# Weighing the expert choices on VectorE behind the route, and dropping a marker instruction

## The chip, the cores and the metric

The kernel runs on one core of a Trainium2 chip. The core has TensorE for matrix products (PE, with its weight loads PEld), VectorE (DVE), ScalarE (ACT), GpSimd (POOL) and SyncE (SP), whose instruction queue here issues all transfers between the chip's memory and the on-chip buffer. Each engine works through its own list of instructions in order; they are tied together by semaphores. The metric is the device time of one execution in microseconds; the median of several runs counts.

## The reference, cut to what matters

Two transformer blocks run on `x` of shape (4, 1024, 128), batch by batch. Block 0 is a retention layer followed by a mixture of experts; block 1 is softmax attention followed by a feed-forward layer on weights and activations rounded to four bits. The change is about the mixture of experts:

```
h = x @ Wm + bm
t = h.reshape(bs * L_ * H, HD)              # 8 small vectors of 16 a row
logits = t @ expert_emb                     # 16 experts each
w = softmax(logits)
topw, topi = top_k(w, 2)
hmid = gelu(einsum('td,edi->tei', t, W1) + b1)   # all 16 experts are computed
eo = einsum('tei,eio->teo', hmid, W2) + b2
comb = (eo at topi * topw).sum over the two chosen
out = comb @ Wo + bo
```

The kernel computes all experts and multiplies by a weight that is zero for those that were not chosen. The *route* finds, for each small vector, the exponentials, their sum and a one-hot of the best and of the second best expert. The *weighing* makes the weights of it: (one-hot 1 + one-hot 2) times the exponentials times 1/sum.

## The kernel before, in words

The program is written by hand, engine by engine; nothing reorders it, so the order of the source is the order on each engine. Five stages follow each other: start-up, retention, routing, experts, then attention with the feed-forward layer of the batch before woven into it.

In the routing stage each of the four batches (index `b`) is worked in two groups (index `g`) of 512 rows. Per batch these steps follow each other:

- VectorE normalises the rows (`norm_group`, L327), TensorE turns them, ScalarE scales and shifts them (L340), TensorE multiplies by `Wm` (L1208), and ScalarE writes `tT` (L918). TensorE then computes the logits (L1215).
- VectorE splits `tT` into three bf16 parts (`split_vectors`, which calls `split`, L355 to L358: a cast, a subtraction, a cast and a subtraction for each group). SyncE stores the parts in memory (L620) and, once they have landed, reads them back in a spread layout with twelve transfers (L625).
- VectorE runs the route on the logits (`route_groups`, L387 to L429: thirteen steps, each for both groups; the last is the reciprocal L429). ScalarE computes the exponentials beside it (L925).
- GpSimd does the weighing (`weigh_groups`): the sum of the two one-hots (L437), times the exponentials (L441), times 1/sum (L447), each step for both groups. The result is `w`.
- TensorE turns `w` (L1223), ScalarE copies it (L930), and SyncE stores it in memory (L632).

VectorE's own order is: split of batch 0, then for each batch `b` the rows of batch `b + 1` normalised, the route of `b`, the split of `b + 1`. SyncE's order is: parts of batch 0, weights of batch 0, parts of batch 1, the first wide copy (`widen(0, 0)`, L640: sixteen transfers of 256 KB each, which spread one weight row over the partitions of an expert), then weights of `b` and parts of `b + 1` in turn, the last weights, and the second wide copy. A split waits until the parts of the batch before have been stored (`e_parts_out`), since it writes the same buffer.

TensorE starts the experts (L1252) once all weights have been turned and copied and all spread transfers have landed.

Throughout the kernel a helper `apart` (L306) issues an instruction that does nothing but count up a semaphore `kept_apart` that nobody waits for. It stands in front of many instructions on VectorE, ScalarE and GpSimd, and the waits written before it sit on that counting instruction and not on the one that does the work. In the traces it is `EVENT_SEMAPHORE` at L306, on `DVEq`, `ACTq` or `POOLq`.

Of the kernel before, what the change touches and what calls it, by code (L numbers as in the profile page):

```python
# [14 lines left out]
ALU = mybir.AluOpType  # L15
# [10 lines left out]
NG = TB // GT  # L26
# [45 lines left out]
def block_model_kernel(nc, io, out):  # L72
    ctx = ExitStack()
    with ctx:
# [191 lines left out]
        stats_ready = sem("stats_ready")  # L266
        kept_apart = sem("kept_apart")
        var_ready = sem("var_ready")
# [34 lines left out]

        def apart(eng):

            eng.sem_inc(kept_apart, 1)  # L306

        def rstd_of_batch(pool, phase, b):

            n = phase * B + b  # L310
            cols = ds(b * TB, TB)
            pool.wait_ge(stats_ready, n + 1)
            apart(pool)
            pool.tensor_tensor(rstd[:, cols], meanvar[:, cols, 1], eps[:, :], ALU.add).then_inc(var_ready, 1)
            pool.wait_ge(var_ready, n + 1)
            apart(pool)
            pool.tensor_tensor(rstd[:, cols], rstd[:, cols], minus_half[:, :], ALU.pow).then_inc(rstd_ready, 1)
# [18 lines left out]
        def modulate_group(act, sg, b, g, layer, shift, scale, frm):  # L336

            act.wait_ge(sg["xnT"], ONE + NG * b + g + 1)
            apart(act)
            act.activation(hT[:, g, :], bank(frm), ACT.Identity, scale=mod_cols[:, layer, scale, ds(b, 1)],  # L340
                           bias=mod_cols[:, layer, shift, ds(b, 1)]).then_inc(sg["hT"], 1)

        def keep_stats(dve, sg, b):

            dve.wait_ge(sg["mv"], ONE + TB * b + TB)
            apart(dve)
            dve.tensor_copy(meanvar[:, ds(TB * b, TB), :], tile_meanvar[:, :, :]).then_inc(stats_ready, 1)
# [83 lines left out]

        def weigh_groups(pool, b):

            R = [{k: v[:, g, :] for k, v in route.items()} for g in range(NG)]
            for g in range(NG):
                pool.wait_ge(e_route[g], ROUTE_STEPS * (b + 1))
                pool.tensor_tensor(R[g]["one2"], R[g]["one1"], R[g]["one2"], ALU.add).then_inc(e["both"], 1)  # L437
            for g in range(NG):
                pool.wait_ge(e["both"], ONE + NG * b + g + 1)
                pool.wait_ge(e["exp"], ONE + NG * b + g + 1)  # L440
                pool.tensor_tensor(R[g]["one2"], R[g]["one2"], R[g]["e"], ALU.mult).then_inc(e["of_both"], 1)  # L441
            for g in range(NG):
                pool.wait_ge(e["of_both"], ONE + NG * b + g + 1)

                pool.wait_ge(e["wT"], ONE + NG * b)
                pool.wait_ge(e["w1_rows"], ONE + 16 * 10)
                pool.tensor_tensor(R[g]["w"].rearrange("p (n e) -> p n e", e=NE), R[g]["one2"].rearrange("p (n e) -> p n e", e=NE),  # L447
                                   small["inv"][:, g, :].unsqueeze(2).broadcast_to([P, GT * GH, NE]), ALU.mult).then_inc(e["w"], 1)
# [41 lines left out]
        def add_group(dve, sg, frm, n, b, g, layer, row):  # L490

            group = ds(TB * b + GT * g, GT)
            gates = mod_rows[:, ds(layer * B + b, 1), row, :].broadcast_to([P, GT, D])
            dve.tensor_tensor(delta_g[:, :, :], frm.rearrange("p (k d) -> p k d", k=GT), gates, ALU.mult).then_inc(sg["delta"], 1)
            dve.wait_ge(sg["delta"], ONE + n + 1)
            dve.tensor_tensor(x[:, group, :], x[:, group, :], delta_g[:, :, :], ALU.add).then_inc(sg["x"], 1)
            dve.wait_ge(sg["x"], ONE + n + 1)
            apart(dve)

        def measure_group(dve, sg, n, b, g):  # L500

            for k in range(GT):
                dve.bn_stats(tile_stats[:, GT * g + k, :], x[:, ds(TB * b + GT * g + k, 1), :]).then_inc(sg["bn"], 1)
            dve.wait_ge(sg["bn"], ONE + GT * n + GT)
            apart(dve)
# [220 lines left out]
        def _(pool):  # L726
# [81 lines left out]
            def feed_rows(b):  # L808
                pool.wait_ge(rstd_ready, 3 * B + b + 1)

                pool.wait_ge(h["rows_step"], ONE + QUANT_STEPS * TB * b)
                for g in range(NG):
                    group = ds(TB * b + GT * g, GT)
                    scale, shift = (mod_rows[:, ds(B + b, 1), row, :].broadcast_to([P, GT, D]) for row in (2, 1))
                    by_tile = rows[:, g, :].rearrange("p (k d) -> p k d", k=GT)
                    mean = meanvar[:, group, 0:1].broadcast_to([P, GT, D])
                    deviation = rstd[:, group].unsqueeze(2).broadcast_to([P, GT, D])
                    for step, (to, in0, in1, op) in enumerate((
                            (rows_x[:, g, :, :], x[:, group, :], mean, ALU.subtract),
                            (rows_x[:, g, :, :], rows_x[:, g, :, :], deviation, ALU.mult),  # L820
                            (by_tile, rows_x[:, g, :, :], scale, ALU.mult),
                            (by_tile, by_tile, shift, ALU.add))):

                        if step:
                            pool.wait_ge(f["xn"], ONE + 3 * (NG * b + g) + step)
                        apart(pool)
                        pool.tensor_tensor(to, in0, in1, op).then_inc(f["xn"] if step < 3 else f["rows"], 1)
# [19 lines left out]
        def _(act):  # L847
# [119 lines left out]
            def attention_batch(b, first, next_b):  # L967

                def take_y(n, p, half):

                    act.wait_ge(a["pv"], ONE + TB * n + GT * half + GT)
                    apart(act)
                    act.activation(yT[:, ds(p, 1), half * GW:(half + 1) * GW].rearrange("p o t -> p (o t)"), bank(6),
                                   ACT.Copy).then_inc(a["y"], 1)
# [631 lines left out]
        def _(dve):  # L1606
# [44 lines left out]
            def retention(b, next_b):  # L1651
# [17 lines left out]
                for step in range(TB + 5):  # L1669
# [28 lines left out]
                    if 0 <= t5:  # L1698

                        dve.wait_ge(r["x"], ONE + n + 1)  # L1700
                        apart(dve)
                        dve.bn_stats(tile_stats[:, t5, :], x[:, ds(TB * b + t5, 1), :]).then_inc(r["bn"], 1)
# [8 lines left out]
                    if 0 <= t5:  # L1711
                        dve.wait_ge(r["bn"], ONE + n + 1)
                        apart(dve)
                        dve.bn_aggr(tile_meanvar[:, t5, :], tile_stats[:, t5, :]).then_inc(r["mv"], 1)
# [40 lines left out]
            def chunk(b, c2, before):  # L1755
# [7 lines left out]
                dve.wait_ge(e[f"wide{c2}1"], ONE + 8 * HD * b + 8 * HD)  # L1763
                apart(dve)
                for j in range(4, GH):
# [15 lines left out]
            def attention_batch(b, first, next_b):  # L1781

                def masked_max(n, step, hh, prev):
# [5 lines left out]
                    elif prev:  # L1789
                        dve.wait_ge(a["pT"], turned(n - 1, step + TB - 2, hh, 1))  # L1790
                    apart(dve)
                    dve.tensor_tensor_reduce(out=probs[:, 2 * (step % 2) + hh, 0:w],  # L1792
# [10 lines left out]
                def pair(n, p, parity, prev, next_turn, tile):  # L1803
                    for step in range(TB):
# [7 lines left out]
                        if not first and not prev and step < NG:  # L1812
                            apart(dve)
                            measure_group(dve, a, NG * (b - 1) + step, b - 1, step)
# [58 lines left out]
                def scale_rows_tile(m, t):  # L1873
                    dve.wait_ge(f["rows"], ONE + NG * b)
                    apart(dve)
                    row_chain.at(ONE + QUANT_STEPS * m)
                    quantise_scale(dve, row_chain, rows_tile(t), D)

                def quantise_rows_tile(m, t):
                    apart(dve)  # L1880
# [3 lines left out]
                    apart(dve)  # L1884

                def update_tile(m, t):
                    dve.wait_ge(h["out"], ONE + m + 1)
                    apart(dve)
# [3 lines left out]
                    apart(dve)  # L1892
                    x_tile = x[:, ds(TB * (b - 1) + t, 1), :].rearrange("p o d -> p (o d)")
# [195 lines left out]
```

## Time and profile before

| what | value |
|---|---|
| median of 3 runs | 2015.61 us (2013.37 to 2015.62) |
| profiled execution: its own time, its span | 2015.48 us, 2013.4 us |
| busy over the span | PE 90%, VectorE 64%, ScalarE 53%, GpSimd 14% |
| start-up, 0 to 48 us | PE busy 26.70 us, VectorE 24.36 us |
| retention, 48 to 248 us | PE 174.06, VectorE 144.08, GpSimd 96.93 |
| routing, 248 to 373.4 us | VectorE 99.74 of 125.40 us, PE 42.57, GpSimd 35.62; transfers 82% |
| experts, 373.4 to 690 us | PE 306.81 of 316.60 us |
| attention, 690 to 1931 us | PE 1219.97 of 1241 us |
| tail, 1931 to 2013.4 us | VectorE 62.31 of 82.40 us, PE 49.24 |

The stage rows are busy times of an engine in a stretch of the one profiled execution. Where an engine is busy for nearly the whole stretch (TensorE in experts and attention), the stretch is as long as that engine's work. In routing none is: VectorE has the most work, and the transfers have the next most.

The chain of work that ended last (followed back from the end of the program) goes to TensorE for 72% of the span, to what the page calls issue for 11%, and to VectorE for 7%.

### The profile page before, as it was taken

The page shows a single profiled execution, that of the slowest core. Times are in us where ns is not written, and L with a number is a line of the kernel's source. Part 1 is how long each engine was busy: PE and PEld are TensorE (multiplying, and loading weights), DVE is VectorE, ACT ScalarE, POOL GpSimd, SP SyncE. Part 2 cuts the span into 40 slices and gives each one's busy share as a digit, 9 for nine tenths or more (in the row PEclk, how much of TensorE's full clock was granted, in tenths as well). Part 3 has the DMA queues.
Part 4 walks back from the last instruction along what each step waited for, and adds up shares of the span by engine and source line. Part 5 has one row for each costly group of instructions (what it writes and reads, how often), then busy time and mean ns, then how long its engine had stood idle before and what let it go on. Part 6 is the DMA issues. An engine that isn't in the chain of part 4 may idle for free.

```text
span 2013.4 us, 36339 instructions
## 1 busy us (share of the span) xinstructions
PE 1819.3 (90%) x13137; PEld 1104.8 (55%) x13137; DVE 1286.5 (64%) x3168; ACT 1074.7 (53%) x2212; POOL 280.4 (14%) x341
## 2 busy tenths in 40 slices
PE   5888752699999899999999999899999999999976
PEld 3555531122222266666766666676666676667664
DVE  5777787333433455556577677567767757677768
ACT  2333321588888566566366566445656536566621
POOL 2444513100000001011111001120010120001110
PEclk8999965799999899999999999999999999999996
DMA  3000059978998100101000100101001010010100
GB/s 113 1 1 1 1 101 143 146 88 105 113 114 98 34 16 16 30 16 30 16 16 16 27 20 16 26 16 31 16 16 30 16 26 16 18 28 16 30 12 21
DMA packets 79198, 80.41 MB, mean 40 GB/s; under 512 B 5945, under 2 KB 59709, under 8 KB 78894
## 3 DMA queue, kind: packets, MB, share of 16 engines
q1 hardware_dynamic: 79021, 78.09, 24.3%
q8 instruction: 108, 1.77, 0.4%
q14 instruction: 69, 0.56, 0.1%
HBM read 70.06 MB, written 7.60 MB: 39 GB/s over the span
## 4 chain that ended last, share of the span: by engine, by line
PE 72%; issue 11%; DVE 7%; POOL 4%; ACT 3%; DMA 2%; SPq 1%; POOLq 0%; DVEq 0%; PEldq 0%; ACTq 0%
PE banks L1417 16%; PE banks L1377 16%; PE banks L1393 14%; PE banks L1342 6%; PE banks L1252 5%; PE banks L1261 4%; PE banks L1345 3%; PE banks L1530 3%; ACT arena L946 2%; DMA parts_dram<-arena 2%; PE banks L1284 1%; POOL arena L779 1%; PE banks L1500 1%; PE banks L1489 1%; PE banks L1485 1%
## 5 line engine op out<-in xcount | busy, mean ns | idle before, releaser
L1792 DVE CUSTOM_DVE_ANT_0 arena<-banks,mod_rows 128x640 f32<-128x640 f32 (+7 forms) x512 | 368.6, 755 | 136.5 <-PE banks L1377 120.8
L990 ACT ACTIVATE arena<-arena 128x640 f32<-128x640 f32 (+7 forms) x512 | 392.5, 770 | 64.5 <-DVE arena L1792 60.7
L1417 PE MATMUL banks<-const,arena 128*128 128x128 f32 x2304 | 363.7, 285 | 1.8 <-DVE arena L539 0.5
L1377 PE MATMUL banks<-arena 64*128 64x512 f32 (+3 forms) x1536 | 338.6, 519 | 5.8 <-DVE arena L1792 5.1
L1417 PEld LDWEIGHTS banks<-const,arena 128*128 128x128 f32 x2304 | 246.3, 141 | 158.4 <-issue 149.8
L537 ACT ACTIVATE arena<-banks 128x512 f32<-128x512 f32 (+3 forms) x384 | 174.5, 489 | 276.5 <-PE banks L1417 276.5
L1393 PE MATMUL banks<-arena 128*64 128x128 f32 x4608 | 309.2, 279 | 1.8 <-DVE arena L539 1.5
L946 ACT ACTIVATE arena<-banks 128x1024 f32<-128x1024 f32 x256 | 248.1, 1021 | 48.8 <-PE banks L1252 47.6
L1393 PEld LDWEIGHTS banks<-arena 128*64 128x64 f32 x4608 | 247.4, 137 | 43.7 <-issue 40.8
L539 DVE COPY arena<-banks 128x512 f32<-128x512 f32 (+3 forms) x384 | 201.8, 553 | 103.6 <-PE banks L1417 99.8
L806 POOL TENSOR_TENSOR arena<-arena,mod_rows 128x256 f32<-128x256 f32 x128 | 90.2, 738 | 1061.0 <-issue 672.1
L1377 PEld LDWEIGHTS banks<-arena 64*128 64x128 f32 x1536 | 151.4, 185 | 134.3 <-issue 99.4
L1748 DVE SCALAR_TENSOR_TENSOR arena<-banks,const,arena 128x512 f32<-128x512 f32 x128 | 95.8, 749 | 198.8 <-PE banks L1261 198.4
L1252 PE MATMUL banks<-arena 99*128 99x512 bf16 x512 | 142.0, 387 | 4.8 <-PEq L1242 1.9
L559 DVE COPY arena<-banks 128x512 f32<-128x512 f32 x96 | 66.3, 691 | 112.2 <-PE banks L1342 78.0
L1261 PE MATMUL banks<-arena 128*32 128x512 f32 x1024 | 137.3, 608 | 0.6 <-ACT arena L946 0.6
L1342 PE MATMUL banks<-arena 128*128 128x512 f32 x256 | 122.2, 603 | 3.3 <-issue 2.2
L1252 PEld LDWEIGHTS banks<-arena 99*128 99x128 bf16 x512 | 34.1, 98 | 146.5 <-ACT arena L946 133.1
L990 ACT ACTIVATION_READ_ACCUMULATOR arena<-arena 128x1 f32 x512 | 97.4, 190 | 0.0
L557 ACT ACTIVATE arena<-banks 128x512 f32<-128x512 f32 x96 | 57.1, 595 | 56.8 <-PE banks L1342 52.2
L1223 PE MATMUL banks<-const,arena 128*128 128x128 f32 x32 | 8.7, 435 | 68.0 <-POOL arena L447 68.0
L1342 PEld LDWEIGHTS banks<-arena 128*128 128x128 f32 x256 | 45.9, 198 | 38.2 <-issue 35.5
(199 smaller groups left out, 2009.1 us busy)
## 6 DMA issues: line engine op xcount, KB each, us to landing
arena<-wT_dram SPq DMA_DIRECT2D x128, 256.0 KB, 18.8
mod_rows<-inv_dram SPq DMA_DIRECT2D x64, 256.0 KB, 4.3
arena<-in_qkv SPq DMA_DIRECT2D x34, 192.0 KB, 4.2
arena<-parts_dram SPq DMA_DIRECT2D x48, 128.0 KB, 5.8
parts_dram<-arena SPq DMA_DIRECT2D x8, 384.0 KB, 9.4
x<-in_x SPq DMA_DIRECT2D x4, 512.0 KB, 9.0
wT_dram<-arena SPq DMA_DIRECT2D x8, 256.0 KB, 5.4
arena<-in_r_const SPq DMA_DIRECT2D x1, 1536.0 KB, 6.8
```

The costliest lines, as they stand in the source:

```text
L537: eng.activation(to, frm, ACT.Copy).then_inc(a["t0_sb"], 1)
L539: eng.tensor_copy(to, frm).then_inc(a["t1_sb"], 1)
L946: act.activation(hidden[:, u, :], banks[:, 2 * (u % 2):2 * (u % 2) + 2, :].rearrange("p n t -> p (n t)"), ACT.Gelu).then_inc(e["gelu"], 1)
L990: act.activation(row, row, ACT.Exp, bias=neg_max[:, u:u + 1], scale=-1.0, accum_out=denom[:, parity, u:u + 1]).then_inc(a["exp"], 1)
L1252: last = pe.matmul(bank(2 * (u % 2) + n), w1_stack[0:KST, pair * P:(pair + 1) * P], stack_flat[0:KST, ds(cj, 1), :].rearrange("k o t -> k ...
L1261: last = pe.matmul(bank(4 + half)[32 * n:32 * n + 32, :], w2_pairs[:, 4 * half + n, :], hidden[:, 2 * half + n // 2, n % 2 * GW:(n % 2 + 1 ...
L1342: last = pe.matmul(bank(to), w_qkv[:, parity, which, :], hT[:, g, :], start=True, stop=True)
L1377: last = pe.matmul(bank(2 * hh + at // GW)[:, 0:w], q_pair[head, parity, i * P:(i + 1) * P], k_pair[head, parity, at:at + w], start=True, ...
L1393: last = pe.matmul(bank(6)[hh * AD:(hh + 1) * AD, i % GT * P:(i % GT + 1) * P], v_pair[:, parity, kk, hh * AD:(hh + 1) * AD], probsT[:, 2 ...
L1417: last = pe.transpose(bank(turn_bank(i, hh, q))[:, kk % GT * P:(kk % GT + 1) * P], probs[:, 2 * (i % 2) + hh, kk * P:(kk + 1) * P], ident)
L1748: dve.scalar_tensor_tensor(out=slot, in0=bank(4 + half), scalar=cst("b2")[:, half:half + 1], in1=slot, op0=ALU.add, op1=ALU.mult).then_inc ...
L1792: dve.tensor_tensor_reduce(out=probs[:, 2 * (step % 2) + hh, 0:w], in0=banks[:, 2 * hh:2 * hh + 2, :].rearrange("p n t -> p (n t)")[:, 0:w ...
```

## The change: what it does

Two things change.

`weigh_groups` is called on VectorE, directly behind `route_groups`, and no longer on GpSimd. Its three steps and their waits are the same.

All calls of `apart` go, and with them the semaphore. The waits written ahead of a call now belong to the instruction behind it; where that one has several waits, all but one sit on a waiting instruction ahead of it.

```diff
-        def apart(eng):
-
-            eng.sem_inc(kept_apart, 1)
...
             act.wait_ge(sg["xnT"], ONE + NG * b + g + 1)
-            apart(act)
             act.activation(hT[:, g, :], bank(frm), ACT.Identity, scale=mod_cols[:, layer, scale, ds(b, 1)],
...
-        def weigh_groups(pool, b):
+        def weigh_groups(dve, b):
...
             for g in range(NG):
-                pool.wait_ge(e_route[g], ROUTE_STEPS * (b + 1))
-                pool.tensor_tensor(R[g]["one2"], R[g]["one1"], R[g]["one2"], ALU.add).then_inc(e["both"], 1)
+                dve.wait_ge(e_route[g], ROUTE_STEPS * (b + 1))
+                dve.tensor_tensor(R[g]["one2"], R[g]["one1"], R[g]["one2"], ALU.add).then_inc(e["both"], 1)
...
             for b in range(0, B):
-                weigh_groups(pool, b)
-
-            for b in range(0, B):
                 rstd_of_batch(pool, 2, b)
...
                 route_groups(dve, b)
+                weigh_groups(dve, b)
                 split_vectors(b + 1)
             route_groups(dve, B - 1)
+            weigh_groups(dve, B - 1)
```

VectorE in the routing stage before, from the end of the route of batch 0 to the split of batch 1 (L429 is the reciprocal, L355 to L358 the split):

```order
L426 TENSOR_REDUCE arena<-arena 128x32 x2
L429 RECIPROCAL arena<-arena 128x32 x2
L355 CAST arena<-arena 128x512
L356 TENSOR_TENSOR arena<-arena 128x512
L357 CAST arena<-arena 128x512
L358 TENSOR_TENSOR arena<-arena 128x512
```

The same place after the change (line numbers have moved up: L420 is the reciprocal, L428, L432 and L438 the weighing, L346 to L349 the split):

```order
L417 TENSOR_REDUCE arena<-arena 128x32 x2
L420 RECIPROCAL arena<-arena 128x32 x2
L428 TENSOR_TENSOR arena<-arena 128x512 x2
L432 TENSOR_TENSOR arena<-arena 128x512 x2
L438 TENSOR_TENSOR arena<-arena 128x512 x2
L346 CAST arena<-arena 128x512
L347 TENSOR_TENSOR arena<-arena 128x512
L348 CAST arena<-arena 128x512
L349 TENSOR_TENSOR arena<-arena 128x512
```

Six instructions have come in between the route and the split, here and for batches 1 and 2.

VectorE before, from the end of the last batch's route to the first work of the experts (L1748 weighs the experts' outputs):

```order
L423 TENSOR_TENSOR arena<-const,arena 128x512 x2
L426 TENSOR_REDUCE arena<-arena 128x32 x2
L429 RECIPROCAL arena<-arena 128x32 x2
L1748 SCALAR_TENSOR_TENSOR arena<-banks,const,arena 128x512 x24
L494 TENSOR_TENSOR delta_g<-banks,mod_rows 128x512
```

The same place after the change (L1732 is now the first work of the experts):

```order
L417 TENSOR_REDUCE arena<-arena 128x32 x2
L420 RECIPROCAL arena<-arena 128x32 x2
L428 TENSOR_TENSOR arena<-arena 128x512 x2
L432 TENSOR_TENSOR arena<-arena 128x512 x2
L438 TENSOR_TENSOR arena<-arena 128x512 x2
L1732 SCALAR_TENSOR_TENSOR arena<-banks,const,arena 128x512 x24
```

The last weighing, whose result TensorE turns before the experts start, now stands on VectorE too; GpSimd's list has lost all 24 instructions of the weighing, and its statistics of routing are followed by those of attention.

## Rows read from the trace of the kernel before

**Rows 1.** Busy time in stretches: us, engines with counts, PEclk, DMA share, GB/s.
```profile
264.00:291.00 27.00, 7.97 (x37) 5.24 (x37) 26.72 (x44) 4.89 (x8) 8.93 (x6) 0.69 0.54 87
318.00:344.00 26.00, 11.28 (x36) 7.37 (x35) 16.34 (x33) 5.05 (x8) 6.95 (x6) 0.57 1.06 155
```

**Rows 2.** The chain of waits in routing: start us, length us, what.
```profile
318.40 25.36 DMA parts_dram<-arena
...
350.33 8.96 DMA parts_dram<-arena
...
364.40 8.20 DMA arena<-parts_dram
...
373.40 1.03 PE banks L1252 x2
```

**Rows 3.** SyncE's queue in order of time: start us, length us, line, transfer, count.
```profile
289.72 1.80 SPq L632 DMA_DIRECT2D wT_dram<-arena  x2
291.57 1.07 SPq L620 DMA_DIRECT2D parts_dram<-arena  x2
294.29 5.53 SPq L625 DMA_DIRECT2D arena<-parts_dram  x12
299.87 13.84 SPq L640 DMA_DIRECT2D arena<-wT_dram  x16
```

**Rows 4.** GpSimd in order of time, weighing of batches 0 and 3.
```profile
286.66 2.70 POOL L447 TENSOR_TENSOR arena<-arena 128x512 f32<-128x512 f32 x2
...
363.39 2.48 POOL L437 TENSOR_TENSOR arena<-arena 128x512 f32<-128x512 f32 x2 [22.38 <-DVE arena L429]
...
368.27 2.08 POOL L447 TENSOR_TENSOR arena<-arena 128x512 f32<-128x512 f32 x2
```

**Rows 5.** TensorE and ScalarE behind the weighing of batch 0, group 1.
```profile
289.41 1.12 PE L1223 MATMUL banks<-const,arena 128*128 128x128 f32 x4 [0.35 <-POOL arena L447]
290.56 0.60 ACT L930 ACTIVATE arena<-banks 128x512 f32<-128x512 f32 x1 [0.87 <-PE banks L1223]
```

**Rows 6.** VectorE in order of time: route steps, splits of batches 1 and 3.
```profile
274.03 1.28 DVE L414 TENSOR_TENSOR arena<-arena 128x512 f32<-128x512 f32 x2
275.23 1.28 DVE L417 TENSOR_TENSOR arena<-arena,const 128x512 f32<-128x512 f32 x2
...
280.49 0.36 DVE L355 CAST arena<-arena 128x512 bf16<-128x512 f32 x1
280.88 1.63 DVE L356 TENSOR_TENSOR arena<-arena 128x512 f32<-128x512 f32 x1
...
289.67 0.69 DVE L358 TENSOR_TENSOR arena<-arena 128x512 bf16<-128x512 f32 x1
...
343.85 0.43 DVE L355 CAST arena<-arena 128x512 bf16<-128x512 f32 x1 [9.66 <-DMA parts_dram<-arena]
344.31 0.69 DVE L356 TENSOR_TENSOR arena<-arena 128x512 f32<-128x512 f32 x1
...
348.60 1.29 DVE L387 TENSOR_REDUCE arena<-banks 128x32 f32<-128x512 f32 x2
```

**Rows 7.** The chain of waits, asked in stretches: first and last L306, one place whole.
```profile
24.40 0.02 POOLq L306
...
686.09 0.02 issue
...
686.84 0.02 DVEq L306
686.86 0.09 issue
...
1968.84 0.02 DVEq L306
```

**Rows 8.** Busy time at the ends of attention's batches 1 and 2.
```profile
1252.91:1292.72 39.81, 35.85 (x277) 24.28 (x278) 28.25 (x72) 20.00 (x47) 3.64 (x6) 0.91 0.08 20
1576.19:1612.19 36.00, 32.65 (x277) 22.48 (x278) 27.56 (x72) 20.12 (x47) 3.64 (x6) 1.00 0.09 21
```

More of the change, by code:

```diff
@@ L345, in keep_stats @@
             dve.wait_ge(sg["mv"], ONE + TB * b + TB)
-            apart(dve)
             dve.tensor_copy(meanvar[:, ds(TB * b, TB), :], tile_meanvar[:, :, :]).then_inc(stats_ready, 1)
@@ L430, in route_groups @@
             assert done == [ROUTE_STEPS] * NG
-        def weigh_groups(pool, b):
+        def weigh_groups(dve, b):
             R = [{k: v[:, g, :] for k, v in route.items()} for g in range(NG)]
             for g in range(NG):
-                pool.wait_ge(e_route[g], ROUTE_STEPS * (b + 1))
-                pool.tensor_tensor(R[g]["one2"], R[g]["one1"], R[g]["one2"], ALU.add).then_inc(e["both"], 1)
+                dve.wait_ge(e_route[g], ROUTE_STEPS * (b + 1))
+                dve.tensor_tensor(R[g]["one2"], R[g]["one1"], R[g]["one2"], ALU.add).then_inc(e["both"], 1)
             for g in range(NG):
-                pool.wait_ge(e["both"], ONE + NG * b + g + 1)
-                pool.wait_ge(e["exp"], ONE + NG * b + g + 1)
-                pool.tensor_tensor(R[g]["one2"], R[g]["one2"], R[g]["e"], ALU.mult).then_inc(e["of_both"], 1)
+                dve.wait_ge(e["both"], ONE + NG * b + g + 1)
+                dve.wait_ge(e["exp"], ONE + NG * b + g + 1)
+                dve.tensor_tensor(R[g]["one2"], R[g]["one2"], R[g]["e"], ALU.mult).then_inc(e["of_both"], 1)
             for g in range(NG):
[L443 to L447, printed above, removed]
+                dve.wait_ge(e["of_both"], ONE + NG * b + g + 1)
+                dve.wait_ge(e["wT"], ONE + NG * b)
+                dve.wait_ge(e["w1_rows"], ONE + 16 * 10)
+                dve.tensor_tensor(R[g]["w"].rearrange("p (n e) -> p n e", e=NE), R[g]["one2"].rearrange("p (n e) -> p n e", e=NE),
                                    small["inv"][:, g, :].unsqueeze(2).broadcast_to([P, GT * GH, NE]), ALU.mult).then_inc(e["w"], 1)
@@ L497, in add_group @@
             dve.wait_ge(sg["x"], ONE + n + 1)
-            apart(dve)
         def measure_group(dve, sg, n, b, g):
@@ L504, in measure_group @@
             dve.wait_ge(sg["bn"], ONE + GT * n + GT)
-            apart(dve)
             for k in range(GT):
@@ L1712, in retention @@
                         dve.wait_ge(r["bn"], ONE + n + 1)
-                        apart(dve)
                         dve.bn_aggr(tile_meanvar[:, t5, :], tile_stats[:, t5, :]).then_inc(r["mv"], 1)
@@ L1763, in chunk @@
                 dve.wait_ge(e[f"wide{c2}1"], ONE + 8 * HD * b + 8 * HD)
-                apart(dve)
                 for j in range(4, GH):
@@ L1812, in pair @@
                         if not first and not prev and step < NG:
-                            apart(dve)
                             measure_group(dve, a, NG * (b - 1) + step, b - 1, step)
@@ L1874, in scale_rows_tile @@
                     dve.wait_ge(f["rows"], ONE + NG * b)
-                    apart(dve)
                     row_chain.at(ONE + QUANT_STEPS * m)
@@ L1879, in quantise_rows_tile @@
                 def quantise_rows_tile(m, t):
-                    apart(dve)
                     quantise_magic(dve, row_chain, rows_tile(t), D)
@@ L1891, in update_tile @@
                     dve.wait_ge(h["delta"], ONE + m + 1)
-                    apart(dve)
                     x_tile = x[:, ds(TB * (b - 1) + t, 1), :].rearrange("p o d -> p (o d)")
```

9 lines of the change are left out of this document (removed).

## The prediction

> **What bounds the kernel now.** I began with the stage table. TensorE fills the experts and attention, so nothing that VectorE or GpSimd does there can shorten them by more than the few gaps that TensorE has. Routing is different: no engine fills it, and it is where the weighing lies. So the question is what sets the moment at which TensorE starts the experts, 373.40 us [rows 2].
>
> The chain of waits, read backwards from that moment, is a chain of transfers: the spread of batch 3 (8.20 us, landed at 372.60), before it the store of batch 3's parts (8.96 us), before it the store of batch 2's parts, which took 25.36 us from its issue at 318.40 [rows 2]. That store is as small as the others. It took so long since SyncE's queue had put sixteen wide copies of 256 KB ahead of it from 299.87 on [rows 3], and the transfer engines were busy without a break: share 1.06 between 318 and 344 us [rows 1]. VectorE stood for 9.66 us in front of the split of batch 3, waiting for that store [rows 6]. So from the spread of batch 1 on (issued from 294.29 [rows 3]) the transfers run back to back, and whatever starts that row of transfers earlier moves the start of the experts by as much.
>
> What held SyncE before 294.29 was the weighing. The weights of batch 0 are stored first (L632), in front of the parts of batch 1. GpSimd ended the weighing at 286.66 + 2.70 = 289.36 [rows 4], TensorE turned the second group until 290.53, ScalarE copied it until 291.16 [rows 5], and only then the second weight store went out and, at 291.57, the stores of the parts [rows 3]; 2.72 us later the first had landed and the spread began.
>
> **The weighing, step by step.** VectorE is busy 26.72 of 27 us in this stretch [rows 1], so six instructions more per batch are not hidden. Their price: pairs of tensor operations of the same shape start 1.20 us apart (274.03, 275.23 [rows 6]), one operation each 0.60 us. Six cost 3.6 us. These rows have two operands in the buffer, as the weighing has.
>
> Against that stands what GpSimd cost VectorE. The split of batch 3 ran alone: 343.85 to 348.60, 4.75 us. The split of batch 1 ran beside the weighing: 280.49 to 289.67 + 0.69 = 290.36, 9.87 us, its subtraction 1.63 instead of 0.69 us [rows 6]. So 5.1 us go and 3.6 us come: VectorE is 1.5 us earlier after each of the batches 0 and 1. For batch 2 nothing overlapped, and 3.6 us are added; VectorE then reaches the split of batch 3 at about 334.2 - 3.0 + 3.6 = 334.8 (334.2 is 343.85 - 9.66), still ahead of the store for which it waits. For batch 3 the weighing lasts 3.6 instead of 368.27 + 2.08 - 363.39 = 6.96 us [rows 4].
>
> The Trainium skill, "VectorE: DVE Perf Modes", section on the TRN2 errata, gives (N+151)/0.96 ns for such an operation, 0.69 us at 512 elements, which is what one row's duration shows; six of them by that figure make an estimate of 4.1 us, and the gain below would be 0.5 us smaller. The starts of the rows overlap by 0.08 us, and I go by them.
>
> Now SyncE after the change. The route of batch 0 ends at 280.49 as before. The second group's `w` is ready at 280.49 + 3.6 + 0.1 = 284.2; the first group's 0.6 us earlier, so TensorE turns group 0 from 283.6 to 284.7 and group 1 to 285.8 (1.12 us each), ScalarE's copy ends 0.63 us later at 286.4 [rows 5]. Before it was 291.16: 4.7 us earlier. The first store of parts follows at 286.8, if the parts are there: the split runs from 284.1, its first half is done at 286.5, its second at 288.9. The first lands 2.72 us after its issue, at 289.5, and the spread begins there; the second store, issued at 288.9, has until 292.3, when six spread transfers are out, which is enough for a landing like the first's. So 294.29 becomes about 289.6: **4.7 us**.
>
> From there the row of transfers is the same work in the same order. The store of batch 2's parts then lands at 343.76 - 4.7 = 339.1; VectorE has been waiting since 334.8, so 4.3 us of cover are left. The split, route and weighing of batch 3 end at 339.1 + 4.8 + 14.8 + 3.6 = 362.3 (14.8 is 348.60 to 363.39), and the last copy of weights at about 364.1; the spread of batch 3 lands at 372.60 - 4.7 = 367.9 and is still last. The experts start 4.7 us earlier. The bounds of this term: if VectorE's own 1.5 us were all that passes on, 1.5; if the last transfers stopped being last, the limit is the copy at 364.1, 8 us.
>
> **The markers.** They cost nothing where the engine is busy anyway. On the chain of waits each shows as 0.02 us for itself and 0.09 us until the next instruction starts, where a wait without one shows 0.02 us [rows 7]: 0.11 us saved. Asked in stretches, the chain names L306 26 times between 24.40 and 1968.84, 8 times on GpSimd's queue and 18 times on VectorE's or ScalarE's. I count the 18, 2.0 us, and the 8 as nothing, as GpSimd's own list is long there. Bounds: 0, and 26 x 0.11 = 2.9 us. The added waits on VectorE (`w` free, first rows loaded) are for things that were done long before.
>
> **The sum.** 2015.48 - 4.7 - 2.0 = 2008.8 for an execution like the profiled one, which lies 0.13 us below the median of 2015.61; so 2008.9 us. What a measurement of this kernel can tell from no change is about 0.2%, 4.0 us: faster is below 2011.6.
>
> **Rivals.**
>
> 1. *Only VectorE's own gain passes on.* If the store of parts takes longer in the new place, as the one at 350.33 did (8.96 us), or the second one holds the spread, the spread starts only as much earlier as the split ends, 1.5 us. Time: 2015.6 - 1.5 - 2.0 = 2012.1, no change. For it: two stores now lie closer to the weight stores. Against it: the transfers have nothing else to do at that moment (share 0.54 [rows 1]).
>
> 2. *The split stays slow.* If its slowness came from running straight behind the route and not from GpSimd, VectorE pays 3.6 us per batch and gets nothing back. It then reaches the split of batch 3 at 334.2 + 3 x 3.6 = 345.0, after the store landed: from this point (343.85) on it decides. The split there would also take 9.9 us and end at 354.9 instead of 348.6; SyncE stored those parts at 350.33, so the store moves by 354.9 - 350.3 = 4.6 us and with it the start of the experts. Time: 2015.6 + 4.6 - 2.0 = 2018.2, slower. Against it: the last subtraction of that split, at 289.67, right behind GpSimd's end at 289.36, took 0.69 us again [rows 4, 6]. The skill's page "SBUF — State Buffer", section "Who interferes with whom", says that a GpSimd operation and a VectorE operation that needs the second read port shut each other out; the long rows agree in kind, though 6.96 + 4.75 = 11.7 us one after the other would have lasted longer than the 9.9 us seen. It is one more reason to give this rival little.
>
> 3. *TensorE's clock.* Of the ends of two batches in attention with the same instructions, one lasted 39.81 us at a mean granted clock of 0.91, the other 36.00 us at 1.00 [rows 8]: after short idle times TensorE fell to 1.2 GHz in one and stayed at 2.4 GHz in the other. With everything earlier by some microseconds, the fall may come in neither, giving 2008.9 - 3.8 = 2005.1, or in both, giving 2012.7. Nothing in the trace says which, and the markers that go there make the idle times only a little shorter.
>
> **Chances.** My forecast, both terms as computed with one fall of the clock: 0.62 (its own range 2006.5 to 2011.3). Rival 1: 0.10. Rival 2: 0.04. Rival 3: neither 0.14, both 0.10. So faster by over 0.2%: 0.76; within: 0.20 (rival 1 and the clock falling in both); slower: 0.04. The range, to hold 8 in 10, reaches from the clock falling in neither to just past rival 1 and the double fall: 2004.8 to 2013.0.
>
> **What would show it.** The split of batch 1 at 4.75 us, starting 3.6 us after the reciprocal; the spread of batch 1 issued near 289.6 instead of 294.29, and the first wide copy by as much earlier; VectorE still waiting for a store ahead of the split of batch 3, for some 4 us; the experts starting near 368 (the markers before it take another half microsecond). Behind that, the stretches of experts and attention as long as before but for tenths at the ends of batches. Wrong it is if the start of the experts moves by under 3 us, if the split keeps 1.6 us rows, if VectorE no longer waits in front of the split of batch 3, or if the experts or attention change their length by over a microsecond other than through the clock.

## The result, and the profile after the change

The changed kernel takes 2004.7 us (median of six runs, 2000.15 to 2010.41) against 2012.81 us for the kernel before on the same chip. The ratio is 0.9957 with a 95% interval of 0.9936 to 0.9977: faster, by 8.7 us by the ratio (8.1 between the medians) where 6.7 were forecast. The time lies 0.1 us below the forecast range; part of that is that the kernel before was itself at 2012.81 us in these runs and not at the 2015.61 from which the forecast counts down. A second set of runs on another chip gave 0.9953 [0.9939, 0.9968]. The sum came out fairly near because two errors partly cancelled: one term was three times too small, the other about twice too large.

The profiled execution took 2006.37 us (span 2004.5), 9.1 us less than the one of before. On the page of the changed kernel VectorE has 24 instructions more and GpSimd 24 fewer, and no engine's share moves by more than a point or two:

```profile
span 2004.5 us, 35905 instructions
PE 1815.0 (91%) x13137; PEld 1095.4 (55%) x13137; DVE 1292.4 (64%) x3192; ACT 1069.0 (53%) x2212; POOL 250.4 (12%) x317
...
L1774 DVE CUSTOM_DVE_ANT_0 arena<-banks,mod_rows 128x640 f32<-128x640 f32 (+7 forms) x512 | 367.3, 755 | 104.7 <-PE banks L1361 100.4
...
L1361 PE MATMUL banks<-arena 64*128 64x512 f32 (+3 forms) x1536 | 333.8, 519 | 5.7 <-DVE arena L1774 5.0
```

The same two groups before the change, both attention's: VectorE's masked maximum over a row of scores, and TensorE's matmuls that make the scores.

```profile
L1792 DVE CUSTOM_DVE_ANT_0 arena<-banks,mod_rows 128x640 f32<-128x640 f32 (+7 forms) x512 | 368.6, 755 | 136.5 <-PE banks L1377 120.8
...
L1377 PE MATMUL banks<-arena 64*128 64x512 f32 (+3 forms) x1536 | 338.6, 519 | 5.8 <-DVE arena L1792 5.1
```

The same 1536 matmuls count 4.8 us less as busy time, and VectorE's idle time ahead of the maximum falls by 32 us. No term of the prediction spoke of these groups.

As far as the spread of batch 1, routing went as the prediction drew it. VectorE in the changed kernel (start, us, line and operation; what ended an idle time in brackets), from the weighing of batch 0 (L428 to L438) to the split of batch 1 (from L346) and the normalising behind it (L320), and then the start of the split of batch 3:

```profile
278.97 1.24 DVE L428 TENSOR_TENSOR arena<-arena 128x512 f32<-128x512 f32 x2
280.11 1.30 DVE L432 TENSOR_TENSOR arena<-arena 128x512 f32<-128x512 f32 x2
281.31 1.30 DVE L438 TENSOR_TENSOR arena<-arena 128x512 f32<-128x512 f32 x2
282.51 0.43 DVE L346 CAST arena<-arena 128x512 bf16<-128x512 f32 x1
282.98 0.69 DVE L347 TENSOR_TENSOR arena<-arena 128x512 f32<-128x512 f32 x1
...
287.27 2.14 DVE L320 TENSOR_SCALAR arena<-x,meanvar,rstd 128x128 f32<-128x128 f32 x8
...
340.00 0.43 DVE L346 CAST arena<-arena 128x512 bf16<-128x512 f32 x1 [7.02 <-DMA parts_dram<-arena]
```

The weighing takes 282.51 - 278.97 = 3.54 us (3.6 forecast), and the split of batch 1 takes 4.76 us (4.75 forecast) where [rows 6] had 9.87. SyncE's queue in the same kernel, to be read against [rows 3]:

```profile
283.84 1.19 SPq L621 DMA_DIRECT2D wT_dram<-arena  x2
285.08 2.51 SPq L609 DMA_DIRECT2D parts_dram<-arena  x2
287.73 5.66 SPq L614 DMA_DIRECT2D arena<-parts_dram  x12
293.44 15.41 SPq L629 DMA_DIRECT2D arena<-wT_dram  x16
...
339.92 5.53 SPq L614 DMA_DIRECT2D arena<-parts_dram  x12
```

And the chain of waits, against [rows 2]:

```profile
313.55 26.36 DMA parts_dram<-arena
...
346.44 9.16 DMA parts_dram<-arena
...
360.72 8.22 DMA arena<-parts_dram
...
369.74 1.02 PE banks L1236 x2
```

The spread of batch 1 goes out 6.56 us earlier than in the execution of before, but the experts start only 3.66 us earlier. Between the two, the wide copies took 15.41 us to issue instead of 13.84, and the store behind them 26.36 instead of 25.36.

Two stretches of that pair of executions have to be set apart first. The start of the split of batch 0, ahead of anything that the change moves in routing, came 1.5 us earlier (257.34 for 258.84). That cannot be put down to the change: in the four executions with the markers as before that split starts at 256.76 to 258.84, in the nine others at 256.21 to 257.92. Second, TensorE's clock. From here on I compare stretches over all executions, by the start of the matmul with the same number in each. "Routing" is from the second multiplication of batch 0 by `Wm`, which starts within half a microsecond of the split of batch 0, to the first matmul of the experts, "rest" from there to the last matmul; "falls" counts the ends of batches in attention at which TensorE drops to 1.2 GHz (what rival 3 is about).

| kernel (label, where it is an experiment) | routing, us | rest, us | falls |
|---|---|---|---|
| before | 114.10 | 1636.39 | 1 |
| before, again (e8) | 113.60 | 1636.87 | 1 |
| before, markers gone (e1) | 113.72 | 1630.64 | 1 |
| before, weighing moved (e2) | 109.59 | 1637.63 | 1 |
| the same again (e9) | 110.33 | 1636.68 | 1 |
| changed | 111.94 | 1631.18 | 1 |
| changed, again (e7) | 113.45 | 1634.17 | 2 |
| changed, third (e11) | 110.95 | 1626.34 | 0 |
| changed, marker at the maximum (e3) | 111.01 | 1635.77 | 1 |
| changed, two markers there (e6) | 112.64 | 1636.42 | 0 |
| changed, waits swapped (e5) | 112.69 | 1633.99 | 2 |
| changed, half of the wide copies late (e4) | 101.60 | 1626.53 | 0 |
| the same again (e10) | 101.63 | 1627.03 | 0 |

Without markers the rest lasts 1626.3 to 1627.0 us with no fall of the clock, 1630.6 to 1631.2 with one, 1634.0 to 1634.2 with two. So a fall costs some 3 to 4 us, and at one fall each the markers in this stretch cost 1636.9 (mean of the four with markers as before) - 1630.9 = 6.0 us. The routing column holds the weighing.

### The profile page after: what moved, and what is told of

It reads as the page before. It is cut to its first block, busy times and chain, and to the rows that moved or that the text cites. A ratio compares the mean times of both kernels' runs of the same rounds, so it can differ in the third digit from the quotient of the medians.

```text
span 2004.5 us, 35905 instructions
## 1 busy us (share of the span) xinstructions
PE 1815.0 (91%) x13137; PEld 1095.4 (55%) x13137; DVE 1292.4 (64%) x3192; ACT 1069.0 (53%) x2212; POOL 250.4 (12%) x317
## 4 chain that ended last, share of the span: by engine, by line
PE 72%; issue 10%; DVE 8%; POOL 4%; ACT 3%; DMA 3%; SPq 1%; POOLq 0%; DVEq 0%; PEldq 0%; ACTq 0%
PE banks L1401 16%; PE banks L1361 15%; PE banks L1377 14%; PE banks L1326 6%; PE banks L1236 5%; PE banks L1245 4%; PE banks L1329 3%; PE banks L1514 3%; ACT arena L931 2%; DMA parts_dram<-arena 2%; PE banks L1268 1%; POOL arena L768 1%; DVE arena L320 1%; PE banks L1484 1%; PE banks L1473 1%
## 5 line engine op out<-in xcount | busy, mean ns | idle before, releaser
L1401 PE MATMUL banks<-const,arena 128*128 128x128 f32 x2304 | 363.6, 285 | 1.8 <-DVE arena L528 0.5
L1361 PE MATMUL banks<-arena 64*128 64x512 f32 (+3 forms) x1536 | 333.8, 519 | 5.7 <-DVE arena L1774 5.0
L1732 DVE SCALAR_TENSOR_TENSOR arena<-banks,const,arena 128x512 f32<-128x512 f32 x128 | 96.0, 750 | 197.8 <-PE banks L1245 197.8
L1361 PEld LDWEIGHTS banks<-arena 64*128 64x128 f32 x1536 | 140.9, 186 | 139.9 <-issue 123.9
L308 POOL TENSOR_TENSOR rstd<-meanvar,eps 128x8 f32<-128x8 f32 x15 | 4.4, 296 | 499.0 <-DVE meanvar L338 489.8
```

The costliest lines, as they stand in the source:

```text
L1361: last = pe.matmul(bank(2 * hh + at // GW)[:, 0:w], q_pair[head, parity, i * P:(i + 1) * P], k_pair[head, parity, at:at + w], start=True, ...
L1401: last = pe.transpose(bank(turn_bank(i, hh, q))[:, kk % GT * P:(kk % GT + 1) * P], probs[:, 2 * (i % 2) + hh, kk * P:(kk + 1) * P], ident)
L1732: dve.scalar_tensor_tensor(out=slot, in0=bank(4 + half), scalar=cst("b2")[:, half:half + 1], in1=slot, op0=ALU.add, op1=ALU.mult).then_inc ...
```

## The experiments

Two parts are in the change: the markers go, and the weighing moves. The first two experiments do one each.

**Markers gone, weighing left on GpSimd** (e1).

```
 def apart(eng):
-    eng.sem_inc(kept_apart, 1)
+    return
```

> The kernel before with the marker instruction gone everywhere; the weighing stays on GpSimd. Theory A (the working of the prediction): the markers cost 2.0 us, so this kernel is 2.0 us below the kernel before, and attention keeps its length. Theory B (from the two traces laid side by side, matmul by matmul): two groups of score matmuls in each pair of heads start 0.09 us earlier without the markers, which makes some 5 us in attention, 1.4 us in start-up and retention and 0.5 us in the tail; so 7 us below the kernel before, and the experts start 1.4 to 1.6 us earlier. In both the routing stage is as before: split of batch 1 about 9.9 us, spread of batch 1 issued about 35.5 us behind its place in the kernel before relative to the split of batch 0 (294.29 - 258.84).

Measured: 2007.95 us, ratio 0.9964 [0.9951, 0.9977], 7.3 us faster than before (2016.2). The forecast's 2.0 is outside the interval (4.6 to 9.9). Its two groups in attention read as those of the changed kernel:

```profile
L1792 DVE CUSTOM_DVE_ANT_0 arena<-banks,mod_rows 128x640 f32<-128x640 f32 (+7 forms) x512 | 367.2, 754 | 104.4 <-PE banks L1377 100.2
...
L1377 PE MATMUL banks<-arena 64*128 64x512 f32 (+3 forms) x1536 | 333.7, 520 | 5.3 <-DVE arena L1792 4.6
```

Routing is unchanged (113.72), the rest 6 us shorter. The markers' gain lies in attention, as theory B has it. The 1.4 us that theory B expected in start-up and retention did not show: the split of batch 0 starts at 257.92 us, within the 256.76 to 258.84 of the kernels with markers. Why the times show 7.3 and this stretch 6.0 is open; the interval holds both.

**Weighing moved, markers kept** (e2).

```
-weigh_groups(pool, b)
+weigh_groups(dve, b)      # called behind route_groups(dve, b), as in the change
```

> The kernel before with the weighing on VectorE behind the route; all markers stay. Theory A: the spread of batch 1 is issued 4.7 us earlier and the experts start 4.7 us earlier, the rest keeps its length: 4.7 us below the kernel before. Theory B1 (the slower transfers belong to the changed order): the spread of batch 1 starts 4.7 us earlier but its transfers come 1.05 us apart instead of 0.98 and the wide copies 2.2 us instead of 2.12, so only about 2 us arrive at the experts and at the end. Theory B2 (the slower transfers were a chance of the one execution): spacing 0.98 and 2.12 us as before, and 4.7 us arrive.

Measured: 2011.78 us, ratio 0.9984 [0.9974, 0.9993], 3.2 us faster (1.4 to 5.2; the forecast's 4.7 is inside). The rest keeps its length, and routing is 3.9 us shorter (two executions of each, mean 113.85 and 109.96). Both parts add up: 7.3 + 3.2 = 10.5 against 8.7 and 9.5 for the whole change in its two sets of runs, within their intervals.

**One marker back, ahead of the masked maximum** (e3), in the changed kernel. It asks whether the gain sits at this one place.

```
+                    dve.sem_inc(kept_apart, 1)
                     dve.tensor_tensor_reduce(out=probs[:, 2 * (step % 2) + hh, 0:w],
```

> The changed kernel with a marker put back at one place alone, ahead of the masked maxima in attention (512 instructions). Theory A: the five maxima that the chain of waits names, 0.11 us each, so 0.6 us above the changed kernel. Theory B: 31 pairs of heads with two places of 0.09 us each, so some 5 us above the changed kernel, all of it between 690 and 1950 us, 0.18 us a pair.

Measured: 2010.52 us, ratio 0.9977 [0.9968, 0.9986], 4 to 5 us slower than the changed kernel. One line gives the groups back what the change had taken from them:

```profile
L1774 DVE CUSTOM_DVE_ANT_0 arena<-banks,mod_rows 128x640 f32<-128x640 f32 (+7 forms) x512 | 367.1, 754 | 105.0 <-PE banks L1361 100.7
...
L1361 PE MATMUL banks<-arena 64*128 64x512 f32 (+3 forms) x1536 | 334.9, 521 | 5.4 <-DVE arena L1774 4.7
```

(the changed kernel on its second chip, e7, with two falls of the clock in its busy time), and with the marker:

```profile
L1776 DVE CUSTOM_DVE_ANT_0 arena<-banks,mod_rows 128x640 f32<-128x640 f32 (+7 forms) x512 | 368.1, 755 | 136.6 <-PE banks L1362 120.8
...
L1362 PE MATMUL banks<-arena 64*128 64x512 f32 (+3 forms) x1536 | 338.7, 519 | 6.0 <-DVE arena L1776 5.2
```

338.7 and 136.6 are the numbers of before (338.6 and 136.5). By the table it costs 1635.77 - 1630.9 = 4.9 us of the 6.0 at one fall each; all other markers together cost the last microsecond of this stretch.

**What in the marker costs** (e5, e6, with the changed kernel again as e7). Taking the marker out also changes which instruction carries the wait for the earlier probabilities. In e5 no marker is there, but the two waits change places; in e6 two markers stand in front of the maximum. In the traces the wait that is written first sits on the instruction itself and the others on a waiting instruction ahead of it, so e5 takes the wait for the scores off the maximum.

```
-                    dve.wait_ge(a["s"], ONE + 2 * TB * n + u + 1)
...
+                    dve.wait_ge(a["s"], ONE + 2 * TB * n + u + 1)
                     dve.tensor_tensor_reduce(   # e5: the wait on the scores now stands last
```

> The changed kernel with the two waits of each masked maximum written in the other order, so that the wait for TensorE's scores sits on a waiting instruction ahead of the maximum and the wait for the turned probabilities on the maximum itself; no instruction more or less. Theory P (what costs is that the wait that ends last sits on an instruction of its own): attention is as slow as with the marker, the score matmuls' group shows some 338.6 us again instead of 333.8, and the time is about 5 us above the changed kernel. Theory Q (what costs is the marker as one more instruction on VectorE): nothing changes, 0 us, 333.8.

```
+                    dve.sem_inc(kept_apart, 1)
+                    dve.sem_inc(kept_apart, 1)
                     dve.tensor_tensor_reduce(   # e6
```

> The changed kernel with two markers ahead of each masked maximum. Theory P: the second marker waits for nothing; it adds at most its own 0.02 to 0.05 us at each of the some 56 places, 1 to 3 us more than one marker, so the score matmuls' group at 339 to 342 us. Theory Q: twice the cost of one, the group at some 343.5 us, about 10 us above the changed kernel.

> The changed kernel once more, beside the two others on one chip, as what they are compared with, and for the pace of the transfers. If their slower pace (1.06 us for a spread transfer, 2.17 for a wide one in its first profile) belongs to the changed order it is there again; if it belongs to the execution, as the same order at 0.92 and 2.04 with the markers kept suggests, it lies anywhere between. The score matmuls' group at 333.8 us; the time 7 to 9 us below the kernel before.

Measured: changed again 2005.7 us (0.9953); waits swapped 2006.77 us, 0.9952 [0.9939, 0.9966]; two markers 2012.61 us, 0.9986 [0.9977, 0.9994]. Swapping the waits costs no time: its rest of 1633.99 us equals the 1634.17 of e7, both with two falls. But the waiting instruction is not free on VectorE. The same maximum and the same score matmuls as in the section on the prediction below, with the waits swapped:

```profile
1112.10 0.69 DVE L1774 CUSTOM_DVE_ANT_0 arena<-banks,mod_rows 128x512 f32<-128x512 f32 x1 [1.10 <-PE banks L1361]
...
1113.43 1.38 PE L1361 MATMUL banks<-arena 64*128 64x512 f32 x8
```

and with two markers:

```profile
1113.98 0.69 DVE L1777 CUSTOM_DVE_ANT_0 arena<-banks,mod_rows 128x512 f32<-128x512 f32 x1 [1.26 <-PE banks L1362]
...
1115.15 1.54 PE L1362 MATMUL banks<-arena 64*128 64x512 f32 x8
```

| ahead of the maximum | VectorE idle, us | TensorE's group, us |
|---|---|---|
| changed: the wait on the maximum itself | 0.99 | 1.36 |
| e5: the wait on an instruction of its own | 1.10 | 1.38 |
| one marker, which takes the waits | 1.17 | 1.45 |
| two markers | 1.26 | 1.54 |

The maximum comes 0.11, 0.18 and 0.27 us later than in the changed kernel, and TensorE's group is 0.02, 0.09 and 0.18 us longer. At this place TensorE has some 0.09 us to spare, and only what goes beyond that reaches it. So the separate wait of e5 is hidden here, one marker is not, and the second marker, which waits for nothing, adds its 0.09 us in full. Of the first marker's 0.18 us, how much is the wait that it took over and how much the counting is not shown. At the other place of a pair of heads VectorE comes to the maximum from its own work (L458), and that wait stays on the maximum in e5, so e5 says nothing of that place.

In sum the second marker costs about as much as the first. With no fall of the clock on either side, two cost 1636.42 - 1626.6 = 9.8 us, and one costs 4.9. The group of scores reads 341.7 us in e6, which theory P would allow too, but the 333.8 that it starts from holds a fall; beside the changed kernel without one (e11, second fence) two markers add 9.6:

```profile
L1777 DVE CUSTOM_DVE_ANT_0 arena<-banks,mod_rows 128x640 f32<-128x640 f32 (+7 forms) x512 | 370.6, 756 | 158.9 <-PE banks L1362 124.9
...
L1362 PE MATMUL banks<-arena 64*128 64x512 f32 (+3 forms) x1536 | 341.7, 518 | 6.0 <-DVE arena L1777 5.1
```

```profile
L1361 PE MATMUL banks<-arena 64*128 64x512 f32 (+3 forms) x1536 | 332.1, 517 | 5.3 <-DVE arena L1774 4.6
```

The medians show less (6.9 us for two). The likely reason is that the changed kernel's runs contain falls and those of e6 hardly any: their mean granted clock is 0.947 to 0.954 and 0.951 to 0.956.

**Half of the wide copies late** (e4), in the changed kernel. The prediction's account of routing rests on the sixteen wide copies standing in front of the store of batch 2's parts. Here eight of them wait until behind the last spread.

```
-            def widen(c2, c):
+            def widen(c2, c, which=(0, 1)):
...
-                for part in range(2):
+                for part in which:
...
-            widen(0, 0)
+            widen(0, 0, (0,))
...
+            widen(0, 0, (1,))      # behind the loop over the batches
```

> The changed kernel with the second half of the first wide copy (eight transfers) issued behind the spread of batch 3 instead of ahead of the stores of batch 2's parts. It asks whether the row of transfers still sets the start of the experts. If it does: the store of batch 2's parts lands about 17 us earlier (eight transfers of 2.15 us), VectorE no longer waits in front of the split of batch 3 (7.0 us of waiting go) and becomes the bound; the split, route, weighing and the turning of batch 3 then end 7 us earlier, near 358 instead of 365, and with the spread of batch 3 landed before that the experts start near 359 instead of 369.7: 10 to 11 us below the changed kernel. If the experts then wait for the second half of the wide copy, part of it comes back as a wait of VectorE in the first chunk. If the row of transfers is not the bound, the time stays that of the changed kernel.

Measured: 1990.72 us, ratio 0.9883 [0.9869, 0.9898], 23.6 us faster than before by the ratio, and faster than both kernels. Routing lasts 101.60 us, 10.0 less than the mean of the eight others with the weighing on VectorE (111.6). The row ahead of the experts on TensorE (L1208 turns the weights in this kernel) names the new bound, VectorE's weighing (L438) of batch 3:

```profile
354.93 1.97 PE L1208 MATMUL banks<-const,arena 128*128 128x128 f32 x8 [21.16 <-DVE arena L438]
```

So the transfers did set the start of the experts. By the table the rest of the gain over the changed kernel is the clock, which fell nowhere in attention in either profile of this kernel. That part was not forecast.

**The pace of the transfers** (e8 to e11). In the changed kernel part of the gain at the spread was lost to slower transfers. To see whether the pace belongs to the kernel, four kernels were profiled once more.

> The kernel before, once more, for the pace of the transfers between the route and the experts. Measured so far, spacing of landings of the spread of batch 1 and of the first wide copies: 0.99 and 2.11 us here, 1.05 and 2.17 in two executions of the changed kernel, 0.92 and 2.04 with the weighing moved and the markers kept, 0.93 and 2.01 with half of the wide copies late. Theory K (the pace belongs to the kernel): 0.99 and 2.11 again, within 0.02. Theory C (chance of the execution): off by 0.03 or more.

> The weighing moved and the markers kept, once more, for the pace of the transfers. Theory K (the pace belongs to the kernel): 0.92 and 2.04 us again, within 0.02, and of the gain at the start of the spread over 4 us reach the experts. Theory C (chance of the execution): anywhere from 0.92 to 1.06, and where it is above 1.02 under 3 us of the gain reach the experts.

> Half of the wide copies late, once more, for the pace of the transfers and for the clock at the end of batch 1 in attention. Theory K (the pace belongs to the kernel): 0.93 and 2.01 us again. Theory C (chance of the execution): off by 0.03 or more. Time 1990 to 1995 us by either, since the transfers no longer bound the start of the experts.

> The changed kernel for the third time, for the pace of the transfers. Theory K (the pace belongs to the kernel): 1.05 and 2.17 us for the third time. Theory C (chance of the execution): with two slow ones so far a faster one must come at some time; 1.02 or less here would speak for it.

Measured, one run each: 2013.3, 2010.02, 1990.52 and 1999.34 us. The row of the stage table for 12 us in which wide copies move (the stretch and its length, busy us of PE, PEld, DVE, ACT and POOL, granted clock, DMA share, GB/s), weighing moved, first and second execution:

```profile
304.00:316.00 12.00, 4.01 (x13) 2.80 (x14) 11.72 (x27) 1.97 (x3) 0.00 (x0) 0.50 1.08 128
```

```profile
304.00:316.00 12.00, 4.21 (x14) 2.87 (x15) 11.72 (x26) 1.97 (x3) 0.00 (x0) 0.50 1.08 120
```

Half of the wide copies late, likewise:

```profile
304.00:316.00 12.00, 4.71 (x14) 3.03 (x15) 11.72 (x26) 1.97 (x3) 0.00 (x0) 0.50 1.08 128
```

```profile
304.00:316.00 12.00, 4.92 (x14) 3.03 (x15) 11.72 (x25) 1.97 (x3) 0.00 (x0) 0.50 1.08 118
```

Two kernels show both paces at the same busy share, so in these the pace does not belong to the kernel. By the spacing that the expectations name, the kernel before had 0.94 and 2.07 us this time, the weighing moved 1.00 and 2.13, half of the wide copies late 1.05 and 2.16: theory C for all three. The changed kernel had 1.04 and 2.17, slow for the third time in three, as theory K has it.

In this window the wide copies run at 126 to 128 GB/s in the three executions with the weighing on GpSimd and in two of ten with it on VectorE, and at 118 to 121 in the other eight. One thing goes with it. In seven executions, the three of the changed kernel among them, the second store of batch 1's parts landed 2.3 to 2.5 us behind the first, and all seven were slow; in the six others it landed 0.9 to 1.3 us behind, and only one of them (e9) was slow. Whether the slow pace comes from the moved weighing by way of these stores was not tested and stays open.

## Why the prediction was wrong, step by step

**The step that failed: the markers' term, forecast 2.0 us, measured 6.0 in the profiles and 7.3 in the times.** The prediction counted markers on the chain of waits: 18 places at 0.11 us, with an upper bound of 26 places or 2.9 us. The price per place was about right (its own rows give 0.11 less the 0.02 of a wait without a marker, so 0.09 and not 0.11). The count was wrong, because the chain cannot see most of the places. Before the change, in one pair of heads in attention (one row of VectorE, two of TensorE):

```profile
1116.41 0.69 DVE L1792 CUSTOM_DVE_ANT_0 arena<-banks,mod_rows 128x512 f32<-128x512 f32 x1 [1.17 <-PE banks L1377]
...
1117.67 1.45 PE L1377 MATMUL banks<-arena 64*128 64x512 f32 x8
...
1121.03 2.23 PE L1377 MATMUL banks<-arena 64*128 64x512 f32 x8
```

The same place after it:

```profile
1112.08 0.69 DVE L1774 CUSTOM_DVE_ANT_0 arena<-banks,mod_rows 128x512 f32<-128x512 f32 x1 [0.99 <-PE banks L1361]
...
1113.52 1.36 PE L1361 MATMUL banks<-arena 64*128 64x512 f32 x8
...
1116.79 2.14 PE L1361 MATMUL banks<-arena 64*128 64x512 f32 x8
```

Eight score matmuls take 1.36 instead of 1.45 us, and the next eight 2.14 instead of 2.23: 0.09 us at two places. The next scores go into banks that the maximum must have read first, and the maximum waits for the scores before. In this round trip a marker on VectorE delays the maximum by 0.18 us (idle 1.17 instead of 0.99), and with it the banks; 0.09 of that reach TensorE's group. But the stretch is shown as busy matmul time, with no idle time in front of it, so the chain goes through TensorE and names no marker. Laid beside each other, the two executions differ by 0.09 us twice per pair of heads (once in the first batch), which over attention adds up to some 5 us. The profile before had this in sight: VectorE idle 136.5 us ahead of the maximum, 120.8 of it ended by the score matmuls, says that these two engines hand banks to each other all through attention. The prediction read "TensorE fills the experts and attention" and took what VectorE does there as hidden. That is the reading that failed, and the sentence under the stage table, that such a stretch is as long as that engine's work, shares the error: the busy time of the score matmuls held the waits.

The prediction named this as what would make it wrong, "if the experts or attention change their length by over a microsecond other than through the clock". From the first of the experts to the start of attention the changed kernel loses 0.6 us against the kernel before; all that it gains behind the routing it gains from there on.

**The weighing's term, forecast 4.7 us.** Its working held up to the spread. Measured from the start of the split of batch 0, so that executions can be compared, the spread of batch 1 goes out after 35.45 us before (294.29 [rows 3] less 258.84) and after 30.39 us in the changed kernel (287.73 - 257.34): 5.06 us earlier, 4.4 to 4.5 in e2 and e9. The next step, that the row of transfers carries this whole to the experts, did not hold in size. Routing is 113.8 us long in the three executions with the weighing on GpSimd and 109.6 to 113.5, mean 111.6, in eight with it on VectorE: on average 2.2 us arrive, under the 3 us that the prediction named as a sign of being wrong. That the transfers still decide is shown by e4; what took the rest is their pace. In this pair sixteen wide copies at 2.17 instead of 2.11 us and twelve spread transfers at 1.06 instead of 0.99 (spacing of their landings, changed and before) lose 1.0 + 0.8 us, and 0.6 us were gone when the first transfer of the spread landed (4.47 us earlier than before, though issued 5.06 earlier): most of the 2.9 us that are missing (5.06 at the spread, 114.10 - 111.94 = 2.16 at the experts).

**The cover.** VectorE waited 7.02 us in front of the split of batch 3, against 4.3 forecast and 9.66 before: the store it waits for came later than forecast, for the same reason.

**Rival 1** (only 1.5 us pass on) came close in size in some executions but not by its mechanism: the stores were not slow in their new place. **Rival 2** (the split stays slow) is dead: 4.76 us, and the first operations of the split run straight behind the weighing at 0.43 and 0.69 us. The Trainium skill, "SBUF — State Buffer", section "Who interferes with whom", has GpSimd and a VectorE operation with two inputs in the buffer compete for a shared port; the trace agrees as far as it goes, 4.76 us with GpSimd's weighing gone against 9.87 beside it.

**Rival 3** (the clock) is real: executions of one kernel differ by it. That the change moves it is not shown. The first 64x512 score group with an idle time ahead of it, at the end of batch 1, reads in the changed kernel, first and third execution:

```profile
1267.72 4.23 PE L1361 MATMUL banks<-arena 64*128 64x512 f32 x8 [1.62 <-DVE arena L1774]
```

```profile
1264.03 2.65 PE L1361 MATMUL banks<-arena 64*128 64x512 f32 x8 [1.38 <-DVE arena L1774]
```

Eight equal matmuls, 4.23 us with the clock fallen to 1.2 GHz among them (granted clock 0.50 from 1268.5 to 1275.3 us) and 2.65 at 2.4 GHz. The three profiled executions of the changed kernel had none, one and two falls and took 1999.34, 2006.37 and 2009.88 us.

The sum, then: 6.0 for the markers and 2.2 on average for the weighing make 8.2, beside 8.7 and 9.5 measured. The forecast was 2.0 and 4.7. One term was too small by 4.0 and the other too large by 2.5. That the sum came as near as it did is luck.

## What to carry to other kernels

Where two engines hand a few banks back and forth, each instruction on the round trip costs, at every trip, what its time exceeds the slack of that trip, even when one of the engines reads as over 90% busy: the wait can be inside that engine's busy time. The chain of waits will not list it, so look for a partner that is idle ahead of its instruction with the full engine as releaser (120.8 of 136.5 us here), and multiply the price by the number of trips, not by the number of rows in the chain. And a gain at the head of a row of transfers should be carried on with the spread that the transfers' own pace has between executions.

## What the runs showed of the hardware that was not expected

- A counting instruction on VectorE made the operation behind it 0.18 us later where it also carried the waits, and 0.09 us later where it waited for nothing; an instruction that only waits made it 0.11 us later. In the round trip with TensorE 0.09 us were to spare, so one and two counting instructions cost 4.9 and 9.8 us over attention and the waiting one nothing that shows. Why counting costs that much is not shown.
- Transfers of the same bytes in the same order ran at 118 to 121 or at 126 to 128 GB/s, at the same busy share of 1.08: one kernel gave 128 and 120 in two executions, another 128 and 118.
- One kernel whose work reached the ends of batches earlier (e4) had no fall of the clock in either of its profiles, and 1990 to 1991 us in all but one run (1994.57). Kernels with markers as before had one in each of four. What decides it was not settled.
